# A graph layer with experts on one Trainium2 core: 15 of every 64 columns of attention rows made on the chip, from 12

## The chip, the cores and the metric

The kernel runs on 1 core of one Trainium2 chip. The metric is the device time of the whole kernel in microseconds: the median of several runs. A profile is one execution of its own, recorded by the hardware. The core's engines are TensorE (PE, matmuls; PEld is its weight load), VectorE (DVE), ScalarE (ACT), GpSimd (POOL) and SyncE (SP, which only issues DMAs). Each has its own stream of instructions and they meet at semaphores.

## The reference, cut to what matters

There are 6250 nodes of 256 features and 100000 edges. A layernorm, a graph convolution and a linear attention come first. Then comes a mixture of 4 experts, whose gate is a graph attention (GAT) over 131072 edges:

```python
h = (x_flat @ W_gat).reshape(M, HEADS, NUM_EXPERTS)          # 4 x 4 = 16 values a node
e = leaky_relu(a_src[src] + a_dst[dst], 0.2)                 # a_src, a_dst: 4 heads each
ee = exp(e - segment_max(e, dst)[dst])
alpha = ee / (segment_sum(ee, dst)[dst] + 1e-16)
agg = segment_sum(h[src] * alpha[:, :, None], dst) + b_gat
scores = layernorm(agg).reshape(M, HEADS, NUM_EXPERTS).mean(1)
# the two best experts of a node, weighted by a softmax of their scores
out = sum_e g_e * (gelu(x @ W1[e] + b1[e]) @ W2[e] + b2[e])
```

For every edge the kernel needs the row of 16 values `h` of its source node, and that source's 4 scores.

## The kernel before

The span has four parts. Up to about 285 us the convolution's edges are sorted by target and the nodes are normalised. Up to about 1465 us GpSimd gathers the convolution's messages (832 indirect DMAs) while TensorE adds them. Up to about 1550 us the layernorm and the 24 GAT values of a node are made (`hrow`: 49 blocks of 128 nodes, stored to `gat_rows` in DRAM too). The GAT stage follows, up to about 2660 us, and behind it a tail that merges the sums, makes the gates and adds up the experts' outputs.

In the GAT stage the sorted edges lie as 128 partitions by 1024 columns. They are worked in `NCH` = 16 chunks of `CW` = 64 columns. A column is 128 edges, one a partition, and needs 128 rows of 24 values in the buffer `R` (two of them, by turns). They come in two ways:

- **Fetched.** GpSimd issues one indirect DMA a column (line 552), `FETCHED` = 52 of a chunk, in order and with nothing between them. Before chunk c it waits for `chunk_done` of chunk c - 2, since that chunk's sum has to be over before the buffer is filled again.
- **Made.** The last `MADE` = 12 columns of a chunk. TensorE spreads the low 7 bits of the sources of two columns over all partitions (`spread_lo`, L1692), VectorE turns them into one-hots (L1008), TensorE multiplies these with `hrow` in two halves of 25 and 24 blocks (`make_rows`, L1705), VectorE multiplies each half with a mask of the high bits (`pick_rows`, L1026) and reduces over the 49 blocks (L1034). The halves take three PSUM banks by turns: a half's matmul waits until the half three before it has been taken (`made_taken`). Later VectorE makes the 4 scores of all made columns of the chunk at once (`score_made`, L1039, L1041).

Beside this run the experts, in units of one expert of one block: 16 units in chunk 0 and 12 in each of the other 15. A unit is `hidden` (TensorE, 16 matmuls as the profile counts, L1474), four gelus (ScalarE, L1380), `outputs` (TensorE, L1680) and `keep_expert` (VectorE, L944). The order is written out by hand and is alike on TensorE and VectorE: in unit i TensorE issues the next unit's `hidden`, this unit's `outputs` and then, if i < 12, column i of the chunk. VectorE keeps the unit's output, picks its column and takes one step of `sum_chunk` of the chunk before. The steps are: mask and scores (unit 0), scans of the target's scores (1), the wait for all gathered rows and the logits (2, beginning at L975), differences (3), the product of the whole chunk (4, L993), and 20 scans in fours of five (5 to 8, L999), after which L1002 signals `chunk_done`. The last chunk's sum is taken behind the last unit, and the tail follows it.

SyncE stores outputs and sums. Once the last unit is kept it issues 12 reloads of expert outputs (512 KB each), then the stores of the last two sums. GpSimd's 49 gathers of the tail wait for those stores.

Of the kernel before, what the change touches and what calls it, by code (L numbers as in the profile page):

```python
# [23 lines left out]
NB = -(-N // P)  # L24
# [6 lines left out]
NE, F = 4, 512  # L31
# [35 lines left out]
NCH = W // CW  # L67
R_BUFS = 2
FIRST_EXPERTS, EXPERTS = 4, 3
MADE = 12  # L70
FETCHED = CW - MADE
PAIRS = NCH * MADE // 2
HALVES = ((0, 25), (25, NB))
assert FIRST_EXPERTS + (NCH - 1) * EXPERTS == NB and MADE <= EXPERTS * NE
KEPT = 12
STORED = NB - KEPT
Y_RING, Y_EARLY = 13, 12
# [10 lines left out]
SCALED = sum(BY_DVE, [])  # L88
RELOADED = [t for t in sum(COMBINE, []) if t < STORED]
assert sorted(sum(COMBINE, [])) == list(range(NB))  # L90


class Carve:
# [14 lines left out]
class Steps:  # L108
# [12 lines left out]
    def do(self, ins):  # L121
        self.did(ins)
        self.settle()
# [37 lines left out]
def layer(nc, io):  # L161
    ctx = ExitStack()
    with ctx:
# [65 lines left out]
        keep = lasting.take(W)  # L229
        made_lo, made_hi = (lasting.take(NCH * MADE, F16) for _ in range(2))  # L230
        in_b = Carve(work, work_words, lasting.at)
# [47 lines left out]
        neg = in_k.take(CW)  # L279
        hi_mask = in_k.take(MADE * NB, F16)  # L280
        y_keep = [acc[:, i * NE * D:(i + 1) * NE * D] for i in range(KEPT)]
# [305 lines left out]
        def _(dve):  # L587
# [190 lines left out]
            def derive_segments():  # L778
# [22 lines left out]
                chosen = gidx.rearrange("p (c j) -> p c j", j=CW)[:, :, FETCHED:]  # L801
                low_m = low_g[:, 0:NCH * MADE]
                for to, op, by in ((made_lo, ALU.bitwise_and, P - 1), (made_hi, ALU.logical_shift_right, 7)):
# [59 lines left out]
            for g in range(GROUPS):  # L863
                for k in range(G):
# [25 lines left out]
                    if g >= SEARCH_AT:  # L890
                        i = (g - SEARCH_AT) * G + k
# [112 lines left out]
            def made_onehots(k):  # L1004
                dve.wait_ge(lo_spread, k + 1)
                if k >= 2:
                    dve.wait_ge(made_psum, 4 * (k - 1))
                V.tensor_scalar(made_oh[k % 2], ps[:, 7, 0:2 * P], tcol[:, 0:1], None, ALU.is_equal  # L1008
                                ).then_inc(made_oh_ready, 1)
# [10 lines left out]
            def pick_rows(c, i):  # L1020
                n = c * MADE + i
                if n % 2 == 0 and n // 2 + 1 < PAIRS:
                    made_onehots(n // 2 + 1)
                for h, (a, b) in enumerate(HALVES):
                    dve.wait_ge(made_psum, 2 * n + h + 1)
                    ins = V.tensor_tensor(picked3[:, :, a:b],  # L1026
                                          ps[:, 4 + (2 * n + h) % 3, 0:(b - a) * HW].rearrange("p (t r) -> p r t", r=HW),
                                          hi_mask[:, i * NB + a:i * NB + b].rearrange("p (x t) -> p x t", x=1
                                                                                     ).broadcast_to((P, HW, b - a)),
                                          ALU.mult)  # L1030
                    ins.then_inc(made_taken, 1)
                at = (FETCHED + i) * ROW
                dve.wait_ge(made_taken, 2 * n + 2)
                do(V.tensor_reduce(R[c % R_BUFS][:, at:at + HW], picked3, AX.X, ALU.add))  # L1034
# [10 lines left out]
            for c in range(NCH):  # L1045
                summing = sum_chunk(c - 1) if c else iter(())
                mask_chunk(c)
                for i in range((FIRST_EXPERTS if c == 0 else EXPERTS) * NE):
                    keep_expert(u + i // NE, i % NE)
                    if i < MADE:  # L1050
                        pick_rows(c, i)
                    next(summing, None)
                u += FIRST_EXPERTS if c == 0 else EXPERTS
                for _ in summing:
                    pass
# [407 lines left out]
        def _(pe):  # L1463
# [131 lines left out]
            def select_rows(b, h):  # L1595
# [8 lines left out]
                ins.then_inc(rows_found, 1)  # L1604

            turn_at = {place_of(step) + TURN_LAG: i for i, (step, _) in enumerate(TURNS)}
            pe.wait_ge(att_in, 32)
            pe.wait_ge(wp_in, 16)
# [89 lines left out]
            def make_rows(n):  # L1698
                if n % 2 == 0 and n // 2 + 1 < PAIRS:
                    spread_lo(n // 2 + 1)  # L1700
                pe.wait_ge(made_oh_ready, n // 2 + 1)
                for h, (a, b) in enumerate(HALVES):
                    if 2 * n + h >= 3:
                        pe.wait_ge(made_taken, 2 * n + h - 2)
                    M(ps[:, 4 + (2 * n + h) % 3, 0:(b - a) * HW], made_oh[n // 2 % 2][:, n % 2 * P:(n % 2 + 1) * P],  # L1705
                      hrow3[:, a:b, 0:HW], start=True, stop=True).then_inc(made_psum, 1)
# [5 lines left out]
            for c in range(NCH):  # L1712
                for i in range((FIRST_EXPERTS if c == 0 else EXPERTS) * NE):
                    n = u * NE + i
                    if n + 1 < NB * NE:
                        hidden((n + 1) // NE, (n + 1) % NE)
                    outputs(n // NE, n % NE)
                    if i < MADE:
                        make_rows(c * MADE + i)
                u += FIRST_EXPERTS if c == 0 else EXPERTS  # L1720

            pe.wait_ge(tails_ready, 1)
# [66 lines left out]
```

## Time and profile before

| | us |
|---|---|
| time, median of 3 runs | 2804.92 (2801.25 to 2808.64) |
| the profiled execution, its own time | 2811.98 |
| its span, first to last instruction | 2810.2 |
| PE busy | 2136.3 (76%) |
| PEld busy | 1637.8 (58%) |
| DVE busy | 2041.7 (73%) |
| ACT busy | 934.0 (33%) |
| POOL busy | 1816.5 (65%) |
| chain that ended last, shares of the span | POOL 39%, PE 18%, DVE 17%, issue 16%, DMA 6%, ACT 3% |

Busy shares are averages over stages of different kinds. The chain is followed back from the last instruction: at each step to what released it, or to the instruction before it on its engine. "Issue" is time in which an engine waited for nothing that the profile shows; between two gathers of GpSimd it is 0.3 us each. The granted clock is that of TensorE, as a share of 2.4 GHz.

### The profile page before, as it was taken

Reading aid. Unit: us, or ns where it says so; the run is one execution under the profiler, and the core shown is the slowest. Engines: PE = TensorE matmul, PEld = TensorE weight load, DVE = VectorE, ACT = ScalarE, POOL = GpSimd, SP = SyncE. Lnnn points to the kernel's source line nnn. Section 1 sums busy time; section 2 is a strip of 40 time slices with the busy share of each in tenths; the row PEclk is TensorE's granted clock in tenths of the full one; section 3 lists DMA queues with packets and bytes.
Section 4 is the critical chain, followed back from the end, with each engine's and each line's share of the span. In section 5 each row is a group of like instructions: output and inputs, shape, how many; then the busy total and the mean of one; then the engine's idle time right before and its main releaser. Section 6 shows DMA issues by size and latency. Waiting matters only on the chain.

```text
span 2810.2 us, 35151 instructions
## 1 busy us (share of the span) xinstructions
PE 2136.3 (76%) x10305; PEld 1637.8 (58%) x10305; DVE 2041.7 (73%) x4324; ACT 934.0 (33%) x2608; POOL 1816.5 (65%) x1799
## 2 busy tenths in 40 slices
PE   0774677777776666666668999899988899999358
PEld 0333455455554544544447888777777777777256
DVE  8588877777777777777766467676667777777574
ACT  4641233333333333333336222222222222222155
POOL 0000777777777776666655777777777777777560
PEclk9986778888888899999995999999999999999669
DMA  5331333333333333333334112222222221111334
GB/s 173 115 118 47 92 101 103 104 107 105 104 105 104 107 109 105 105 104 105 104 107 144 36 41 58 46 46 46 46 46 46 51 48 38 23 23 23 127 114 166
DMA packets 149596, 238.26 MB, mean 85 GB/s; under 512 B 44008, under 2 KB 109276, under 8 KB 149152
## 3 DMA queue, kind: packets, MB, share of 16 engines
q0 software_dynamic: 69728, 120.10, 18.1%
q1 hardware_dynamic: 79680, 115.90, 12.0%
q8 instruction: 87, 1.43, 0.2%
q14 instruction: 101, 0.83, 0.1%
HBM read 175.39 MB, written 60.45 MB: 84 GB/s over the span
## 4 chain that ended last, share of the span: by engine, by line
POOL 39%; PE 18%; DVE 17%; issue 16%; DMA 6%; ACT 3%; ACTq 1%; DVEq 0%; POOLq 0%
POOL work L552 36%; DMA work<-messages,work 6%; PE ps L1535 6%; PE ps L1474 5%; DVE work L725 4%; DVE acc L610 3%; DVE acc L611 2%; PE ps L1752 2%; POOL first_target_terms L569 2%; ACT acc L1316 1%; PE ps L1602 1%; PE ps L1487 1%; ACT acc L1246 1%; PE ps L1735 1%; DVE x_sb L776 1%
## 5 line engine op out<-in xcount | busy, mean ns | idle before, releaser
L552 POOL DMA_INDIRECT work<-messages,work x832 | 885.7, 1065 | 570.2 <-DVE signal_word L711 278.7
L552 POOL DMA_INDIRECT work<-gat_rows,work x832 | 821.7, 988 | 253.6 <-issue 253.6
L1535 PE MATMUL ps<-work 128*128 128x256 f32 x1664 | 558.9, 440 | 155.7 <-DMA work<-messages,work 117.8
L1316 ACT ACTIVATE acc<-work 128x256 f32 x832 | 346.6, 417 | 793.3 <-DVE work L725 732.8
L725 DVE SCALAR_TENSOR_TENSOR work<-work,ps 128x256 f32<-128x256 f32 x831 | 397.2, 478 | 251.6 <-PE ps L1535 226.9
L1535 PEld LDWEIGHTS ps<-work 128*128 128x128 f32 x1664 | 311.2, 212 | 313.7 <-DMA work<-messages,work 210.1
L1380 ACT ACTIVATE work<-ps,b_col 128x128 f32<-128x128 f32 x784 | 224.1, 369 | 657.4 <-PE ps L1474 657.2
L1474 PEld LDWEIGHTS ps<-acc,work 128*128 128x128 f32 x3136 | 399.9, 200 | 55.0 <-issue 7.9
L1474 PE MATMUL ps<-acc,work 128*128 128x128 f32 x3136 | 399.2, 283 | 0.0
L1680 PE MATMUL ps<-work 128*128 128x256 f32 x1568 | 372.0, 380 | 0.8 <-ACT work L1380 0.8
L1705 PE MATMUL ps<-hrow,work 128*128 128x400 f32 (+1 forms) x768 | 302.5, 514 | 80.0 <-DVE work L1026 80.0
L1474 PE MATMUL ps<-work 128*128 128x256 f32 (+1 forms) x980 | 230.1, 369 | 145.2 <-DVE x_sb L776 76.2
L1680 PEld LDWEIGHTS ps<-work 128*128 128x128 f32 x1568 | 284.2, 191 | 31.8 <-ACT work L1380 1.0
L1474 PEld LDWEIGHTS ps<-work 128*128 128x128 f32 x980 | 171.4, 207 | 202.0 <-issue 94.0
L1705 PEld LDWEIGHTS ps<-hrow,work 128*128 128x128 f32 x768 | 140.1, 194 | 145.5 <-DVE work L1026 88.3
L1026 DVE TENSOR_TENSOR work<-ps,work 128x400 f32<-128x400 f32 (+1 forms) x384 | 209.9, 562 | 19.2 <-PE ps L1705 10.5
L1034 DVE TENSOR_REDUCE work<-work 128x16 f32<-128x784 f32 x192 | 186.2, 970 | 6.6
L944 DVE TENSOR_TENSOR work<-ps,work 128x256 f32<-128x256 f32 x148 | 62.6, 423 | 125.1 <-PE ps L1680 121.8
L975 DVE TENSOR_TENSOR work<-work 128x256 f32<-128x256 f32 x16 | 12.6, 789 | 163.0 <-DMA work<-gat_rows,work 163.0
L714 DVE TENSOR_TENSOR work<-iota_h,work 128x1024 f32<-128x1024 f16 x104 | 127.5, 1226 | 0.0
L1474 PE MATMUL ps<-acc 128*128 128x512 f32 x196 | 102.6, 651 | 0.0
L999 DVE TENSOR_TENSOR_SCAN work<-work 128x64 f32<-128x64 f32 x320 | 94.5, 367 | 2.1
(293 smaller groups left out, 2460.4 us busy)
## 6 DMA issues: line engine op xcount, KB each, us to landing
experts_out<-work SPq DMA_DIRECT2D x37, 512.0 KB, 2.7
work<-experts_out SPq DMA_DIRECT2D x37, 512.0 KB, 6.1
work<-messages,work POOLq DMA_INDIRECT x832, 2.8
work<-gat_rows,work POOLq DMA_INDIRECT x832
work<-x_n_t SPq DMA_DIRECT2D x98, 128.0 KB, 2.1
running_sums<-work SPq DMA_DIRECT2D x16, 768.0 KB, 4.6
x_n_t<-acc SPq DMA_DIRECT2D x49, 128.0 KB, 1.8
messages<-acc SPq DMA_DIRECT2D x49, 128.0 KB, 1.7
```

The costliest lines, as they stand in the source:

```text
L552: gp.indirect_dma_start(out=dest, out_offset=None, in_=table, in_offset=bass.IndirectOffsetOnAxis(ap=column, axis=0)).then_inc(arrived, 16)
L714: V.tensor_tensor(oh[g % 2].rearrange("p (a b) -> p a b", b=P), iota_h[:].rearrange("p (a b) -> p a b", a=1).broadcast_to((P, G, P)), dlo[ ...
L725: V.scalar_tensor_tensor(run[n % R_RING], run[(n - 1) % R_RING], same[:, n:n + 1], ps[:, 5 + n % BANKS, 0:D], ALU.mult, ALU.add).then_inc( ...
L999: st.did(V.tensor_tensor_scan(o[:, f], f4[:, h], x, o_old[:, f, CW - 1:CW] if c else 0.0, ALU.mult, ALU.add))
L1026: ins = V.tensor_tensor(picked3[:, :, a:b], ps[:, 4 + (2 * n + h) % 3, 0:(b - a) * HW].rearrange("p (t r) -> p r t", r=HW), hi_mask[:, i * ...
L1034: do(V.tensor_reduce(R[c % R_BUFS][:, at:at + HW], picked3, AX.X, ALU.add))
L1316: A(acc[:, bass.ds(at, D)], run[n % R_RING], ACT.Copy).then_inc(conv_kept, 1)
L1380: ins = A(hT[n % 2][:, c * P:(c + 1) * P], ps[:, n % 2, c * P:(c + 1) * P], ACT.Gelu, bias=b1_col[:, e * FC + c:e * FC + c + 1])
L1474: ins = M(out, left[c], right[c], start=(c == 0), stop=(c == C - 1))
L1535: M(ps[:, 5 + n % BANKS, 0:D], oh[n // G % 2][:, n % G * P:(n % G + 1) * P], rows[n % ROWS_RING], start=True, stop=True).then_inc(conv_psu ...
L1680: ins = M(ps[:, 2 + n % 2, 0:D], hT[n % 2][:, f * P:(f + 1) * P], w2[:, (e * FC + f) * D:(e * FC + f + 1) * D], start=(f == 0), stop=(f == ...
L1705: M(ps[:, 4 + (2 * n + h) % 3, 0:(b - a) * HW], made_oh[n // 2 % 2][:, n % 2 * P:(n % 2 + 1) * P], hrow3[:, a:b, 0:HW], start=True, stop=T ...
```

## The change

`MADE` goes from 12 to 15, so `FETCHED` goes from 52 to 49. The columns made are no longer the first units of a chunk, one each, but spread by `made_at(c, i)`: column j of a chunk falls in the unit i for which `i * 15 // units <= j < (i + 1) * 15 // units`. In chunk 0 (16 units) unit 0 has none and the others one each. In the other chunks (12 units) units 3, 7 and 11 have two, the others one. The mask of the high bits and the scores of a chunk's made columns grow with `MADE`. All lines below the new function stand 6 further down (L1026 becomes L1032).

```diff
--- before.py
+++ after.py
@@ -67,11 +67,11 @@
 NCH = W // CW
 R_BUFS = 2
 FIRST_EXPERTS, EXPERTS = 4, 3
-MADE = 12
+MADE = 15
 FETCHED = CW - MADE
 PAIRS = NCH * MADE // 2
 HALVES = ((0, 25), (25, NB))
-assert FIRST_EXPERTS + (NCH - 1) * EXPERTS == NB and MADE <= EXPERTS * NE
+assert FIRST_EXPERTS + (NCH - 1) * EXPERTS == NB
 KEPT = 12
 STORED = NB - KEPT
 Y_RING, Y_EARLY = 13, 12
@@ -88,6 +88,12 @@
 SCALED = sum(BY_DVE, [])
 RELOADED = [t for t in sum(COMBINE, []) if t < STORED]
 assert sorted(sum(COMBINE, [])) == list(range(NB))
+
+
+def made_at(c, i):
+
+    units = (FIRST_EXPERTS if c == 0 else EXPERTS) * NE
+    return range(i * MADE // units, (i + 1) * MADE // units)
 
 
 class Carve:
@@ -1047,8 +1053,8 @@
                 mask_chunk(c)
                 for i in range((FIRST_EXPERTS if c == 0 else EXPERTS) * NE):
                     keep_expert(u + i // NE, i % NE)
-                    if i < MADE:
-                        pick_rows(c, i)
+                    for j in made_at(c, i):
+                        pick_rows(c, j)
                     next(summing, None)
                 u += FIRST_EXPERTS if c == 0 else EXPERTS
                 for _ in summing:
@@ -1715,8 +1721,8 @@
                     if n + 1 < NB * NE:
                         hidden((n + 1) // NE, (n + 1) % NE)
                     outputs(n // NE, n % NE)
-                    if i < MADE:
-                        make_rows(c * MADE + i)
+                    for j in made_at(c, i):
+                        make_rows(c * MADE + j)
                 u += FIRST_EXPERTS if c == 0 else EXPERTS
 
             pe.wait_ge(tails_ready, 1)
```

GpSimd, the GAT stage: `work<-gat_rows` is the gather of one column, `first_row` a single gather ahead of them, `running_sums` the tail's. Before:

```order
L552 DMA first_row<-gat_rows,first_i 128x24
L552 DMA work<-gat_rows,work 128x24 x832
L552 DMA work<-running_sums,endrow_i 128x24 x49
```

Now:

```order
L558 DMA first_row<-gat_rows,first_i 128x24
L558 DMA work<-gat_rows,work 128x24 x784
L558 DMA work<-running_sums,endrow_i 128x24 x49
```

Three gathers of each chunk are gone, and nothing else moved on this engine.

VectorE, unit 3 of chunk 5 and the start of unit 4: L944 keeps an output, L1008 is a one-hot, L1026 twice and L1034 pick a column, L983 to L989 are the sum's step. Before:

```order
L944 TENSOR_TENSOR work<-ps,work 128x256
L1026 TENSOR_TENSOR work<-ps,work 128x16x25
L1026 TENSOR_TENSOR work<-ps,work 128x16x24
L1034 TENSOR_REDUCE work<-work 128x16
L983 TENSOR_TENSOR work<-work 128x256
L985 TENSOR_TENSOR work<-work 128x4
L988 TENSOR_TENSOR work<-work 128x4x63
L989 TENSOR_TENSOR work<-work 128x256
L944 TENSOR_TENSOR work<-ps,work 128x256
```

Now, with each line 6 further down:

```order
L950 TENSOR_TENSOR work<-ps,work 128x256
L1014 TENSOR_SCALAR work<-ps,tcol 128x256
L1032 TENSOR_TENSOR work<-ps,work 128x16x25
L1032 TENSOR_TENSOR work<-ps,work 128x16x24
L1040 TENSOR_REDUCE work<-work 128x16
L1032 TENSOR_TENSOR work<-ps,work 128x16x25
L1032 TENSOR_TENSOR work<-ps,work 128x16x24
L1040 TENSOR_REDUCE work<-work 128x16
L989 TENSOR_TENSOR work<-work 128x256
L991 TENSOR_TENSOR work<-work 128x4
L994 TENSOR_TENSOR work<-work 128x4x63
L995 TENSOR_TENSOR work<-work 128x256
```

A second column stands ahead of the same step of the sum, and the one-hot of the pair has come before it.

TensorE, unit 7 of chunk 2 with the units around it: L1474 is `hidden`, L1680 `outputs`, L1692 the spread of a pair, L1705 the two halves of a column. Before:

```order
L1474 MATMUL ps<-acc,work 128x128 x8
L1680 MATMUL ps<-work 128x256 x4
L1705 MATMUL ps<-hrow,work 128x400
L1705 MATMUL ps<-hrow,work 128x384
L1474 MATMUL ps<-acc,work 128x128 x8
L1680 MATMUL ps<-work 128x256 x4
L1692 MATMUL ps<-ident_h,work 128x128 x2
L1705 MATMUL ps<-hrow,work 128x400
```

Now, with two columns between an output and the next `hidden`:

```order
L1480 MATMUL ps<-acc,work 128x128 x8
L1686 MATMUL ps<-work 128x256 x4
L1698 MATMUL ps<-ident_h,work 128x128 x2
L1711 MATMUL ps<-hrow,work 128x400
L1711 MATMUL ps<-hrow,work 128x384
L1711 MATMUL ps<-hrow,work 128x400
L1711 MATMUL ps<-hrow,work 128x384
L1480 MATMUL ps<-acc,work 128x128 x8
L1686 MATMUL ps<-work 128x256 x4
L1698 MATMUL ps<-ident_h,work 128x128 x2
```

The four halves of such a unit follow each other with nothing between them; the units around it are as before.

## Rows read from the trace of the kernel before

**Rows 1.** The page's part 5, two groups: line, engine, work, count | busy, mean ns | idle before, releaser
```profile
L552 POOL DMA_INDIRECT work<-gat_rows,work x832 | 821.7, 988 | 253.6 <-issue 253.6
...
L1034 DVE TENSOR_REDUCE work<-work 128x16 f32<-128x784 f32 x192 | 186.2, 970 | 6.6
```

**Rows 2.** The table by stretch: start:end length, busy us (count) of each engine, PEclk, DMA share, GB/s
```profile
1570.00:1704.40 134.40, 134.40 (x804) 113.50 (x803) 83.95 (x162) 35.69 (x117) 102.52 (x105) 1.00 0.20 47
2041.00:2108.00 67.00, 61.69 (x348) 51.30 (x348) 47.66 (x95) 16.93 (x51) 51.16 (x52) 0.95 0.21 48
```

**Rows 3.** VectorE's waits: line <- releaser: us in total, times, longest
```profile
DVE work L975 <- DMA work<-gat_rows,work: 163.0, 15, 25.1
```

**Rows 4.** Two lines of code: duration ns min/median/max, first to last start; forms
```profile
L552 POOL DMA_INDIRECT work<-gat_rows,work x832: 940/944/3252, 1570.0 to 2644.0; - x167
...
L975 DVE TENSOR_TENSOR work<-work x16: 786/789/793, 1642.2 to 2646.4; 128x256 f32<-128x256 f32 x16
```

**Rows 5.** GpSimd in time: start, length, engine, line, work [idle before <- releaser]
```profile
1984.73 2.49 POOL L552 DMA_INDIRECT work<-gat_rows,work  x1 [0.30 <-issue]
...
2604.04 0.94 POOL L552 DMA_INDIRECT work<-gat_rows,work  x1 [0.30 <-issue]
...
2643.99 0.94 POOL L552 DMA_INDIRECT work<-gat_rows,work  x1 [0.30 <-issue]
```

**Rows 6.** VectorE in time, from the start of one sum over a chunk
```profile
1974.17 0.79 DVE L975 TENSOR_TENSOR work<-work 128x256 f32<-128x256 f32 x1 [10.88 <-DMA work<-gat_rows,work]
...
1976.62 0.43 DVE L944 TENSOR_TENSOR work<-ps,work 128x256 f32<-128x256 f32 x1
...
1983.79 2.72 DVE L993 TENSOR_TENSOR work<-work 128x1024 f32<-128x1024 f32 x1
1986.54 0.42 DVE L944 TENSOR_TENSOR work<-ps,work 128x256 f32<-128x256 f32 x1
...
1988.94 1.52 DVE L999 TENSOR_TENSOR_SCAN work<-work 128x64 f32<-128x64 f32 x5
...
1990.72 0.48 DVE L1008 TENSOR_SCALAR work<-ps,tcol 128x256 f32<-128x256 f32 x1
```

**Rows 7.** TensorE in time: chunk 0, and after a stop in chunk 6 (x is matmuls)
```profile
1554.20 1.99 PE L1680 MATMUL ps<-work 128*128 128x256 f32 x8 [0.79 <-ACT work L1380]
...
1613.27 1.89 PE L1680 MATMUL ps<-work 128*128 128x256 f32 x8
...
1616.78 1.89 PE L1680 MATMUL ps<-work 128*128 128x256 f32 x8
...
1979.02 3.14 PE L1474 MATMUL ps<-acc,work 128*128 128x128 f32 x16
1982.00 1.89 PE L1680 MATMUL ps<-work 128*128 128x256 f32 x8
...
1985.04 1.95 PE L1474 MATMUL ps<-acc,work 128*128 128x128 f32 x16
1986.83 1.89 PE L1680 MATMUL ps<-work 128*128 128x256 f32 x8
...
1991.82 1.89 PE L1680 MATMUL ps<-work 128*128 128x256 f32 x8
```

**Rows 8.** Reloads, a stretch of their burst, and the landing of gathers in 2712:2722
```profile
2616.78 5.92 SPq L474 DMA_DIRECT2D work<-experts_out  x12
...
2635.00:2640.00 5.00, 0.00 (x0) 0.00 (x0) 0.00 (x0) 0.00 (x0) 3.78 (x4) 0.50 0.64 242
...
DMA to landing us min/median/max: 5.1/5.1/5.9
```

**Rows 9.** The end: line that signals a finished sum; first gather and first merge behind it
```profile
L1002 DVE MEMSET signal_word<- x16: 59/59/59, 1672.8 to 2660.1; 128x1 f32 x16
...
2664.93 1.48 POOL L552 DMA_INDIRECT work<-running_sums,endrow_i  x1 [19.99 <-DMA running_sums<-work]
...
2688.84 0.20 DVE L1142 TENSOR_TENSOR work<-work,neg_e 128x40 f32<-128x40 f32 x1 [0.23 <-DVE work L1140]
```

## The prediction

> **What bounds the kernel now.** The chain of waits comes first (its shares stand in the table ahead): GpSimd holds the largest, so the end is set by gathers for much of the span. Next the table by stretch, for the GAT stage (about 1550 to 2645). GpSimd issues 52 gathers a chunk and never waits for a buffer: the line of the gathers shows 832 of them, and all of the idle time before them is "issue", about 0.3 us each [rows 1]. TensorE is busy for nearly all of the first two chunks at a granted clock of 1.00 (2.4 GHz), but for only 61.7 of 67 us in a later one, at 0.95 on the mean [rows 2]. The waits say why: VectorE stands 163.0 us in 15 waits for gathered rows [rows 3], and TensorE, at most a unit and a half ahead of it, stops behind it. So in steady state GpSimd sets the chunk at 67.2 us ((2644.0 - 1570.0) / 831 x 52) [rows 4], and the other two idle some 11 and 5 us of it in that wait. The first of VectorE's 16 sums over a chunk (1642.2) is the one that did not wait; the last began at 2646.4, 2.4 us after the last gather was issued [rows 4]. What follows is fixed to that moment. I therefore work out when this last sum can begin.
>
> **GpSimd: what is removed.** 3 gathers a chunk, 48 in all. In a quiet stretch 32 gathers go from 2604.04 to 2643.99, 1.248 us each [rows 5]; the average over the stage is 1.292. The difference, 0.044 x 832 = 37 us or 2.3 a chunk, is not spread over the gathers: one gather of 2.49 us stands at 1984.73 beside VectorE's product over a whole chunk (L993, 1983.79, 2.72 us) [rows 5, 6]. That product is made once a chunk however many columns are fetched. So I take 48 x 1.248 = 59.9 us, against 48 x 1.292 = 62.0 if the extra time went with the gathers. The last gather then issues at 2644.0 - 59.9 = 2584.1.
>
> The gathers issued while VectorE's reduce of a picked column runs (0.97 us each) would be the loss here: 48 more reduces, and in the worst case each would hold GpSimd for its length, 46.6 us, which leaves only 13. The quiet stretch above can't tell (VectorE idles in most of it), but the mean can: 192 reduces of 0.97 us [rows 1] would be 186 us of delay, and the whole excess over 1.248 is 37. I take nothing. The Trainium skill, SBUF — State Buffer, "Who interferes with whom", says that a VectorE instruction with two inputs in SBUF, or in a two-port mode, can block GpSimd, while one with at most one input there cannot. The product L993 has two, the pick L1026 has one (the other is in PSUM), the reduce one. By the rule the saving is 59.9 and not 62.0, as in the row; by the plain average it would be 62.0.
>
> **TensorE: what is added.** A unit (one expert of one node block) without a column goes from 1613.27 to 1616.78, 3.51 us. Twelve units with one column each go from 1554.20 to 1613.27, 4.92 each; in steady state 1982.00, 1986.83, 1991.82 give 4.91 for the mean of one without and one with the spread of a pair [rows 7]. So a column costs 1.41 us. A chunk becomes 12 x 3.51 + 15 x 1.41 = 63.3 us, against 49 gathers of 1.248 + 2.3 = 63.5 us on GpSimd. The two are level; this balance decides the case. Over the stage: 196 x 3.51 + 240 x 1.41 = 1026.4 us from 1554.2, less the first half of a unit that the end does not need (1.8), gives 2578.8 for TensorE's last matmul. VectorE needs about 5 us more (an estimate from the durations of rows 6: a column and a half 3, scores and scans 2): ready at about 2584. GpSimd's rows come at 2586.5 or later. But the two start unevenly: with the change VectorE reaches the first sum about 4.2 us later than 1642.2 (three columns in chunk 0), GpSimd delivers it at about 1636. From there both advance by the same 63 us, so VectorE arrives late by some 10 us at first and still by some 5 after the last full chunk; its 163.0 us of waits vanish but for the last few, and with them TensorE's stops. A stall also costs a cold start: at 1979.02 the first half-unit after one took 3.14 us where 1.95 (at 1985.04) is usual [rows 7]; the granted clock had fallen while TensorE waited. That 1.2 us a chunk goes too, and I have counted units at 1.00 only.
>
> **VectorE: what is added.** Keep and one column take 2.40 us (1986.54 to 1988.94), a one-hot of a pair 0.48 every other column, so a column costs about 2.06 + 0.20 = 2.26 [rows 6]. VectorE was busy 47.7 us of a chunk [rows 2]; plus 3 x 2.26 and about 0.3 for the wider mask and scores is 54.8, under 63.3. But the sum's steps fall on units 2 to 8, and one of the units with two columns (3, 7, 11) is unit 3. Unit by unit, VectorE less TensorE: unit 2, 2.6 + 2.45 (step 1974.17 to 1976.6) - 4.92 = +0.1; unit 3, 4.9 + 2.0 - 6.3 = +0.5; unit 4, 2.6 + 2.75 - 4.92 = +0.4; units 5 and 6, 2.6 + 1.5 - 4.92 = -0.8 each; unit 7, 4.9 + 1.5 - 6.3 = 0. VectorE falls behind by 1.0 us at most and recovers. In a double unit TensorE's fourth half (three PSUM banks go round) needs the first one taken: it comes 1.97 us after the first started, and the first is taken about 1.65 after (an estimate: some 0.25 to start, 0.42 to keep the output, 0.48 for the one-hot, 0.5 for the pick). So 0.3 us of lag fits at unit 3, where there is 0.1. I take no stall, with 0 to 0.5 us for each of the 45 doubles as the bounds (nothing before shows one). The wait is TensorE's; behind it stand the next experts' matmuls, and ScalarE's gelus behind those.
>
> **Buffers.** GpSimd may refill a buffer when the sum two chunks back is done. In the first that was 1672.8, 30.6 us after its start [rows 4, 9]; with two doubles in between and 10 us of lateness it is some 46 us into a 63.5 us chunk, 17 us of slack: nothing.
>
> **The end.** When the last expert output is kept, SyncE issues 12 reloads of 512 KB at 2616.78, and the DMA engines stay full until about 2640 [rows 8]. Before, this was over before the last gather. Now it runs from about 2580 to 2603 and covers it. Gathers in such a burst land after 5.1 us, to 5.9 [rows 8]; the last one of the stage, in quiet, let the sum begin 2.4 us after its start [rows 4, 5]. Their issue did not slow: the 32 gathers above ran through the burst. So the last rows come 2.7 us later: 2586.5 + 2.7 = 2589.2. The bounds are 0 and 3.5. The chunk's sum ends 13.7 us after its start (2660.1 - 2646.4), so its store goes out at 2603, as the burst ends. The gathers behind that store start at 2664.93 after 20 us of waiting [rows 9]; the merge reads the first ten of them at 2688.84; ten gathers of 1.25 and a landing of 2.4 end at 2679.8, so 9 us of delay would be hidden. TensorE is at 1.2 GHz for the carry matmuls either way, as it idles 43 us before them now and some 20 then.
>
> **Sum.** 2646.4 becomes 2589.2: 57.2 us less. The profiled execution took 2811.98 (span 2810.2) and would take 2755. The median of three is 2804.92, 7 us under it; there I forecast 2804.9 - 57.2, rounded to **2748**.
>
> **Rivals.**
> 1. *TensorE becomes the bound.* It stands level with GpSimd, so anything that slows it shows. If the granted clock stays at 0.95 as in the steady stretches, the 1.2 us a chunk stays: 15 x 1.2 = 18 us, the sum begins at 2602, 2761. If each double stalls 0.5 us, 45 x 0.5 = 22 us: 2606, 2765. For it: 3 us of margin. Against it: the first two chunks ran 134 us at 1.00 [rows 2], and TensorE kept its pace of 4.83 and 4.99 to a unit from 1982.00 on, while VectorE trailed it: a unit's outputs were done at 1983.9 and kept at 1986.54 [rows 6, 7].
> 2. *Doubles serialise (slower than before).* The double's second column needs banks that VectorE frees, in unit 3 in the middle of its heaviest steps. If TensorE had to wait out a whole VectorE column (2.5 us) at each of the 45 doubles, the sum would begin at 2584 + 112 = 2696, 50 us later than now: 2855. It is a loss from 62 / 45 = 1.4 us a double on. Against it: the three banks above.
> 3. *GpSimd's extra time goes with the gathers* (62.0), and the burst does not touch the last gather: 2743.
> 4. *GpSimd is held by the added reduces:* 13 us saved, 2792. The rows speak against it.
> That the change does nothing can be left out: the order has 784 gathers and 15 columns a chunk.
>
> **Chances.** Forecast, with its tie of both engines (2743 to 2756), 0.66; rival 1, 0.20; rival 3 or better, 0.07; rival 4 with a few us of another loss, ending within 0.3% of now, 0.02; rival 2, 0.05. About 0.3% (8 us) is what a measurement of this kernel tells from nothing. Faster 0.93, same 0.02, slower 0.05. Range 2742 to 2768: the low end is rival 3 with a us of scatter, the high end rival 1 with both its prices in part.
>
> **What would show it.** Right: 784 gathers, their first to last start about 1014 us apart; L981 (L975 before) waiting only at the last one or two chunks; TensorE at 1.00 over the whole stage, 63.3 us a chunk; no stall at the lines of the picks; the last sum near 2589. Wrong: TensorE idle behind VectorE inside chunks (rivals 1, 2); GpSimd waiting for a finished sum; gathers of 1 to 2 us beside reduces; the merge waiting for its gathers.

## The result, and the profile after

The changed kernel takes 2760.7 us (2759.1 to 2763.7, 4 runs) against 2806.8 beside it (2801.3 to 2813.2, 4 runs): a ratio of 0.9833 (0.9815 to 0.9851), 46 us less. The forecast was 2748, 57 us less, with a range of 2742 to 2768. The profiled executions took 2811.98 and 2759.7.

The changed kernel's page, the groups that answer to [rows 1]; L1711 are the matmuls of the made columns:

```profile
L558 POOL DMA_INDIRECT work<-gat_rows,work x784 | 784.9, 1001 | 238.9 <-issue 238.9
...
L1711 PE MATMUL ps<-hrow,work 128*128 128x400 f32 x960 | 357.4, 500 | 0.5 <-DVE work L1032 0.5
```

GpSimd still never waits for a buffer: all its idle time in the stage is the 0.3 us of issue. Its mean gather is 1001 ns, where it was 988. TensorE stands half a microsecond in all behind VectorE at its made columns.

The table by stretch, the same two as in [rows 2]:

```profile
1570.00:1704.40 134.40, 134.40 (x786) 111.31 (x785) 94.44 (x178) 34.08 (x111) 102.10 (x107) 1.00 0.20 46
2041.00:2108.00 67.00, 67.00 (x389) 54.84 (x387) 58.37 (x116) 17.29 (x53) 51.38 (x52) 1.00 0.21 48
```

TensorE is busy through the later stretch too, and its granted clock stays at 1.00 where it was 0.95. VectorE has gone from 47.7 to 58.4 us of 67 (a chunk of 63.2 us leaves room for part of the next in that stretch).

The gathers of the stage, and the start of a sum over a chunk (L981, which was L975), with what it waited for, as in [rows 4]:

```profile
L558 POOL DMA_INDIRECT work<-gat_rows,work x784: 940/945/2592, 1567.8 to 2590.3; - x196
...
L981 DVE TENSOR_TENSOR work<-work x16: 785/791/792, 1644.2 to 2595.5; 128x256 f32<-128x256 f32 x16
...
  DMA work<-gat_rows,work: 17.3, 2
```

The 163.0 us of VectorE's waits [rows 3] are 17.3, nearly all of it in front of the last sum. The 783 steps from first to last gather take 1022.5 us; before, 831 took 1074.0.

The waits of the stage and of the tail behind it:

```profile
POOL work L558 <- DMA running_sums<-work: 22.7, 1, 22.7
DVE work L981 <- DMA work<-gat_rows,work: 17.3, 2, 16.5
```

TensorE in time around unit 3 of chunk 1, and its last matmuls of the stage:

```profile
1660.30 1.89 PE L1686 MATMUL ps<-work 128*128 128x256 f32 x8
...
1665.30 1.89 PE L1686 MATMUL ps<-work 128*128 128x256 f32 x8
1667.03 1.48 PE L1711 MATMUL ps<-hrow,work 128*128 128x400 f32 x4
1668.35 0.28 PE L1698 MATMUL ps<-ident_h,work 128*128 128x128 f16 x2
1668.46 1.54 PE L1711 MATMUL ps<-hrow,work 128*128 128x400 f32 x4
1669.83 1.95 PE L1480 MATMUL ps<-acc,work 128*128 128x128 f32 x16
1671.62 1.68 PE L1686 MATMUL ps<-work 128*128 128x256 f32 x7
...
2571.44 2.80 PE L1711 MATMUL ps<-hrow,work 128*128 128x400 f32 x8
```

From 1665.30 to 1671.62 goes a unit with two columns: 6.32 us, and 5.00 for the unit ahead of it (1660.30 to 1665.30). These are 3.51 + 2 x 1.41 and, within 0.01, the longer of the units with one column in [rows 7]; TensorE does not wait between the halves, and only the spread of the next pair (L1698) stands between the two columns.

The end: the reloads (SPq), GpSimd's last gather, VectorE's last scans ahead of the last sum, the sum itself (L981), and the first merge that reads gathered sums:

```profile
2572.26 6.31 SPq L480 DMA_DIRECT2D work<-experts_out  x12
...
2590.33 0.94 POOL L558 DMA_INDIRECT work<-gat_rows,work  x1 [0.30 <-issue]
...
2577.94 1.08 DVE L977 TENSOR_TENSOR_SCAN work<-work,ad_last 128x64 f32<-128x64 f32 x4
2595.50 0.79 DVE L981 TENSOR_TENSOR work<-work 128x256 f32<-128x256 f32 x1 [16.48 <-DMA work<-gat_rows,work]
...
2637.69 0.20 DVE L1148 TENSOR_TENSOR work<-work,neg_e 128x40 f32<-128x40 f32 x1
```

This execution began its first gather 2.2 us earlier than the one before (1567.8 against 1570.0), by nothing that the change touches: over the 14 profiles here it lies between 1560.3 and 1572.4. So I count from there. The last sum began 1076.4 us after the first gather and now begins 1027.7 after: **48.7 us less, of 57.2 forecast**. The 8.5 that are missing are GpSimd's: its stretch shrank by 51.5 us and not by 59.9. Where they went shows in GpSimd's gathers:

```profile
1943.90 0.94 POOL L558 DMA_INDIRECT work<-gat_rows,work  x1 [0.30 <-issue]
1945.15 0.95 POOL L558 DMA_INDIRECT work<-gat_rows,work  x1 [0.30 <-issue]
1946.40 1.38 POOL L558 DMA_INDIRECT work<-gat_rows,work  x1 [0.30 <-issue]
1948.09 0.95 POOL L558 DMA_INDIRECT work<-gat_rows,work  x1 [0.30 <-issue]
```

and in VectorE's instructions beside them:

```profile
1943.97 1.04 DVE L1032 TENSOR_TENSOR work<-ps,work 128x400 f32<-128x400 f32 x2
1945.04 0.97 DVE L1040 TENSOR_REDUCE work<-work 128x16 f32<-128x784 f32 x1
1946.04 0.93 DVE L1018 TENSOR_TENSOR work<-iota_h,work 128x735 f16<-128x735 f16 x1
...
1948.04 1.20 DVE L1032 TENSOR_TENSOR work<-ps,work 128x400 f32<-128x400 f32 x2
```

The gather at 1946.40 takes 1.38 us and not 0.94. It stands beside L1018, the mask of a chunk, which has both inputs in SBUF. The gather at 1945.15, beside a reduce (L1040), and those beside picks (L1032, one input in PSUM) take 0.94 or 0.95. To see all of it I took each gather of the stage that was over 0.975 us, its excess over 0.945, and put it down to the instruction with two inputs in SBUF that overlapped it most. us lost, by that instruction:

| kernel | L993 product | L983, L988 differences | L975 logits | mask | scores, scans, rest | sum |
|---|---|---|---|---|---|---|
| before | 23.9 | 4.2 | 3.0 | 2.6 | 2.6 | 36.3 |
| changed (15 made) | 23.6 | 6.8 | 1.4 | 6.7 | 5.7 | 44.2 |
| changed, once more | 23.9 | 7.3 | 0.9 | 6.9 | 5.4 | 44.4 |
| second columns in units 2 to 4 | 35.4 | 4.4 | 1.9 | 1.4 | 4.3 | 47.4 |
| mask made twice | 31.2 | 4.3 | 0.4 | 8.2 | 4.4 | 48.5 |
| no mask | 22.0 | 2.2 | 2.7 | none | 4.5 | 31.4 |
| 14 made | 25.5 | 4.1 | 3.3 | 0.0 | 2.2 | 35.1 |

(Lines by their numbers in the kernel before.) The changed kernel loses 7.9 us more, which is most of what the sum lacked. Of it 4.1 are the mask's, 2.6 the differences' and 3.1 those of scores and scans; the logits' fell by 1.6, and the product's did not move.

### The profile page after: what moved, and what is told of

Its sections match the earlier page's. It is cut to its first block, busy times and chain, and to the rows that moved or that the text cites. A ratio compares the mean times of both kernels' runs of the same rounds, so it can differ in the third digit from the quotient of the medians.

```text
span 2757.5 us, 35848 instructions
## 1 busy us (share of the span) xinstructions
PE 2169.0 (79%) x10545; PEld 1649.3 (60%) x10545; DVE 2151.3 (78%) x4492; ACT 933.3 (34%) x2608; POOL 1777.1 (64%) x1751
## 4 chain that ended last, share of the span: by engine, by line
POOL 37%; PE 19%; DVE 17%; issue 16%; DMA 7%; ACT 3%; ACTq 1%; DVEq 0%; POOLq 0%
POOL work L558 35%; PE ps L1541 6%; DMA work<-messages,work 6%; PE ps L1480 6%; DVE work L731 4%; DVE acc L616 3%; DVE acc L617 2%; POOL first_target_terms L575 2%; PE ps L1758 2%; ACT acc L1322 1%; PE ps L1493 1%; PE ps L1608 1%; ACT acc L1252 1%; PE ps L1741 1%; DVE x_sb L782 1%
## 5 line engine op out<-in xcount | busy, mean ns | idle before, releaser
L558 POOL DMA_INDIRECT work<-gat_rows,work x784 | 784.9, 1001 | 238.9 <-issue 238.9
L1480 PEld LDWEIGHTS ps<-acc,work 128*128 128x128 f32 x3136 | 382.6, 193 | 51.2
L1480 PE MATMUL ps<-acc,work 128*128 128x128 f32 x3136 | 383.4, 276 | 0.0
L1711 PE MATMUL ps<-hrow,work 128*128 128x400 f32 x960 | 357.4, 500 | 0.5 <-DVE work L1032 0.5
L1686 PEld LDWEIGHTS ps<-work 128*128 128x128 f32 x1568 | 283.0, 190 | 31.4 <-ACT work L1386 0.9
L1032 DVE TENSOR_TENSOR work<-ps,work 128x400 f32<-128x400 f32 x480 | 259.6, 561 | 21.7 <-PE ps L1711 11.8
L1040 DVE TENSOR_REDUCE work<-work 128x16 f32<-128x784 f32 x240 | 232.8, 970 | 8.3
L1711 PEld LDWEIGHTS ps<-hrow,work 128*128 128x128 f32 x960 | 172.5, 190 | 82.6 <-DVE work L1032 3.5
L616 DVE TENSOR_TENSOR acc<-acc 128x512 f32<-128x512 f32 x132 | 91.3, 692 | 4.6
```

The lines of the kernel that those rows point to most:

```text
L558: gp.indirect_dma_start(out=dest, out_offset=None, in_=table, in_offset=bass.IndirectOffsetOnAxis(ap=column, axis=0)).then_inc(arrived, 16)
L616: st.did(V.tensor_tensor(to_lo, lo_, hi_[:, :, ::-1] if mirrored else hi_, ALU.min))
L1032: ins = V.tensor_tensor(picked3[:, :, a:b], ps[:, 4 + (2 * n + h) % 3, 0:(b - a) * HW].rearrange("p (t r) -> p r t", r=HW), hi_mask[:, i * ...
L1480: ins = M(out, left[c], right[c], start=(c == 0), stop=(c == C - 1))
L1686: ins = M(ps[:, 2 + n % 2, 0:D], hT[n % 2][:, f * P:(f + 1) * P], w2[:, (e * FC + f) * D:(e * FC + f + 1) * D], start=(f == 0), stop=(f == ...
```

## The experiments

Theory A: GpSimd's issue is held by VectorE's instructions with two inputs in SBUF, and how much each costs depends on where in a gather it begins (its phase, below). Before, VectorE waited for GpSimd's last row in 15 of 16 chunks, so each of these sums began at the same point of GpSimd's stream; now it does not. Rival B: the 8 us are a chance of one execution. Rival C: they go with the number of gathers, or with VectorE's load as such.

**The change once more.**

> The changed kernel once more, timed beside the others of this call. Both theories: the last sum over a chunk begins some 1027 us after the first gather of the GAT stage, 2760 us. Theory A (GpSimd's issue is held by VectorE's instructions with two inputs in SBUF, and loses 44 us in this kernel where it lost 36 before) expects the first to last gather start again near 1022 us, within 2. Rival B (the 8 us are a chance of that one execution) expects it nearer to the 1014 of the sum, or spread by 5 us or more from one profile to another.

Measured: 2759.7 us (2758.3 to 2768.1), ratio 0.9833 (0.9813 to 0.9854).

```profile
L558 POOL DMA_INDIRECT work<-gat_rows,work x784: 940/944/2592, 1569.8 to 2592.1; - x196
```

1022.3 us from first to last gather, where it was 1022.5. Rival B is out: an execution repeats its held gathers, and the table's parts, to a few tenths.

**Without the mask.** The comparison goes into the pick.

> The mask of the high bits, one instruction a chunk with both inputs in SBUF (0.93 us), is gone. The comparison is folded into the pick: (block number == high bits of the column) x PSUM, one instruction with one SBUF input and one PSUM input as before. The high bits are held in 32 bits, so the work buffer is 64 words larger. Theory A: the 6.7 us that gathers beside the mask lost go, so the last gather starts about 1016 us after the first, and the kernel takes some 6 us less than the changed kernel, 2754. Rival C (the extra time goes with the gathers or with VectorE's load as such): no change of the gathers, 2760. Should the folded pick be longer than the product by over 0.1 us, VectorE falls back in double units and TensorE shows stops.

```diff
-                mask_chunk(c)
-   ins = V.tensor_tensor(picked3[:, :, a:b], <half in PSUM>, hi_mask[<column i>], ALU.mult)
+   ins = V.scalar_tensor_tensor(picked3[:, :, a:b], iota_f[<blocks a to b>], made_hi[:, n:n + 1],
+                                <half in PSUM>, ALU.is_equal, ALU.mult)
```

Measured: 2752.4 us, ratio 0.9804 (0.9787 to 0.9821), against 0.9833 for the change timed beside it (0.9813 to 0.9854; the two intervals just overlap).

```profile
L557 POOL DMA_INDIRECT work<-gat_rows,work x784: 940/944/2609, 1565.0 to 2574.3; - x196
```

The stretch is 1009.3 us, 13 less than the changed kernel's where 6.7 were expected: the mask's loss is gone, and the differences' fell from 7 to 2 with the new phase. The folded pick takes 0.62 us and not 0.56, which TensorE does not notice. The direction was right and the size was half of what came.

**The mask twice.**

> The mask of a chunk is made twice in a row, with the same result. Theory A: one or two more gathers a chunk stand beside it and GpSimd loses up to 0.9 us a chunk more, 7 to 14 us over the stage; the last gather starts 1029 to 1036 us after the first, 2767 to 2774. Rival C: VectorE has about 9 us of room in a chunk, so nothing moves: 1022, 2760.

```diff
                 mask_chunk(c)
+                mask_chunk(c)
```

Measured: 2764.0 us (2761.6 to 2765.6), ratio 0.984 (0.982 to 0.986); 1568.6 to 2594.8, 1026.2 us, 4 more than with one mask. Both limits of theory A (7 and 14) were too high. The extra loss does not even stand at the mask (8.2 against 6.9) but at the product (31.2 against 23.9), which now begins elsewhere in a gather. The time alone does not tell this from no change.

**The second columns where VectorE is busiest.**

> The second columns of chunks 1 to 15 fall in units 2, 3 and 4, where VectorE's steps of the sum are longest, and not in 3, 7 and 11. My account of VectorE's lag: unit 2 adds 1.0, unit 3 0.5, unit 4 1.3, so it trails by nearly 3 us at unit 4 and TensorE stops for 1 to 2 us a chunk; TensorE's last matmul comes 15 to 30 us later than 2574, which passes the 11 us that it is ahead of GpSimd by: 2762 to 2780. The rival that the spread is worth nothing: TensorE without stops, 2760.

```diff
-    return range(i * MADE // units, (i + 1) * MADE // units)
+    if c == 0:
+        return range(i * MADE // units, (i + 1) * MADE // units)
+    extra = lambda k: min(max(k - 2, 0), 3)
+    return range(i + extra(i), i + 1 + extra(i + 1))
```

Measured: 2759.9 us (2759.4 to 2763.3), the same as the change. The waits, and the outputs' matmuls from first to last:

```profile
PE ps L1714 <- DVE work L1035: 9.6, 29, 0.5
...
DVE work L984 <- DMA work<-gat_rows,work: 4.9, 1, 4.9
...
L1689 PE MATMUL ps<-work x1568: 379/379/483, 1550.5 to 2587.7; 128*128 128x256 f32 x196
```

TensorE does stop: 29 listed waits of up to 0.5 us, and 1037.2 us from first to last output, 18.1 more than the changed kernel's 1019.1 (1552.1 to 2571.2). This is within the 15 to 30 that I gave. Only 9.6 of the 18.1 are listed as waits; where the rest stands I have not found. The kernel's time was expected at 2762 to 2780 and does not show it: VectorE had 16.5 us in hand at the end and not 11; here it waits only 4.9 there. So the spread over units 3, 7 and 11 keeps TensorE without stops, and at 15 columns that is not yet worth time.

**Only the spread, with 12 columns.**

> Only the second half of the change: 12 columns made as before, spread by the new rule. In chunks 1 to 15 the rule gives one column to each of the 12 units, as before; only in chunk 0 do they fall on other units. GpSimd still issues 832 gathers and sets the pace. Both theories: as before, 2807, and VectorE's waits for gathered rows stay near 163 us. If the spread had a worth of its own, chunk 0 alone could show it, under 2 us.

```diff
-MADE = 15
+MADE = 12
```

Measured: 2811.9 us (10 runs) beside 2812.9 (15 runs), ratio 0.9993 (0.9984 to 1.0003). VectorE waits 159.1 us for rows, in 15 waits. The spread alone is worth nothing; all of the gain is the three columns.

**14 columns.**

> 14 columns made, 50 fetched. 16 gathers of 1.248 us more than with 15: 20 us. TensorE's chunk is 42.1 + 19.7 = 61.9 us against GpSimd's 62.4 + 2.3 to 2.8. Theory A: VectorE waits for rows again in the later chunks, so it is locked to GpSimd once more and the time lost beside its instructions goes back towards 36 us; 2772 to 2780, the last gather 1037 to 1043 us after the first. Rival C (loss in proportion to gathers, 1.304 each): 1043 and 2781.

Measured: 2771.6 us, ratio 0.985 (0.9834 to 0.9866).

```profile
L558 POOL DMA_INDIRECT work<-gat_rows,work x800: 943/947/3251, 1569.0 to 2603.9; - x160
...
DVE work L981 <- DMA work<-gat_rows,work: 53.8, 12, 17.4
```

VectorE waits for rows in 12 of 16 chunks again. The mask, though longer than before the change (0.87 us), costs GpSimd nothing: it begins 0.02 to 0.24 us into a gather in every chunk and is over before the next one begins. The loss is back at 35.1 us. The gathers take 1034.9 us, 2 less than my lower limit. This speaks for the phase: 14 and 15 columns have the same kinds and nearly the same numbers of VectorE's instructions, and differ by 9 us in what GpSimd loses.

**16 columns.**

> 16 columns made, 48 fetched. GpSimd's last gather comes some 20 us earlier, but TensorE has 16 columns of 1.41 us more, 22.6, and had 11 us to spare at the end with 15 (last matmul 2574, VectorE ready 2579, sum begun at 2595.5). So TensorE sets the end: the last sum begins at about 2579 + 22.6 = 2602, 6 us later than with 15: 2766 (2760 to 2772). VectorE never waits for rows. If stops appear in the four double units, more.

Measured: 2778.3 us (2768.4 to 2778.8), ratio 0.9874 (0.9859 to 0.9889).

```profile
POOL work L558 <- DVE signal_word L1008: 29.1, 10, 3.1
...
PE ps L1711 <- DVE work L1032: 7.9, 15, 0.5
...
L1686 PE MATMUL ps<-work x1568: 379/379/483, 1544.5 to 2597.0; 128*128 128x256 f32 x196
...
L981 DVE TENSOR_TENSOR work<-work x16: 787/790/793, 1640.1 to 2604.8; 128x256 f32<-128x256 f32 x16
```

The profiled execution is the fastest of the four (2768.4 us): its first gather began at 1560.3, 7.5 us earlier than the changed kernel's. The median of 2778.3 lies above the 2772 that I gave as the limit. TensorE sets the end, as expected, and the chain now runs the other way round: GpSimd waits 29.1 us in 10 waits for a finished sum (L1008) before it may fill a buffer. VectorE waits for no row. The last sum begins 1044.5 us after the first gather, 16.8 later than with 15 and not 6: TensorE's outputs take 1052.5 us from first to last, 33.4 more than with 15, where 16 columns of 1.41 make 22.6. Listed waits of 7.9 us in the double units are part of the difference; some 3 us remain unexplained.

**Reloads behind the last sum.**

> The change as it is, but SyncE issues the 12 early reloads (and the thirteenth) only behind the store of the last sum. In the changed kernel the last gather lands 5.2 us after its start, in the burst of these reloads. Theory (landing in the burst): the last sum begins 2.4 us after the last gather, 2.8 earlier; the store before GpSimd's wait is free of the burst too; the reloads run in the 45 us between the last sum and the first use of them and stay hidden: 2756 to 2758. Rival: the reloads are late for the combination of outputs or delay the gathers of the tail, 2760 to 2770.

```diff
-                    if u == NB:
-                        <wait for the stores of outputs>, then load_y(n) for n in range(Y_EARLY)
             store_sums(NCH - 1)
+            <wait for the stores of outputs>, then load_y(n) for n in range(Y_RING)
```

Measured: 2760.6 us (2760.1 to 2764.3), ratio 0.9811 (0.9798 to 0.9825).

```profile
L555 POOL DMA_INDIRECT work<-gat_rows,work x784: 942/947/3332, 1570.1 to 2596.6; - x196
...
L978 DVE TENSOR_TENSOR work<-work x16: 785/790/793, 1646.3 to 2599.1; 128x256 f32<-128x256 f32 x16
```

The sum now begins 2.5 us after the last gather, where it was 5.2 in the changed kernel: the landing is as expected. But GpSimd's stretch is 1026.5 us, 4 longer than in the changed kernel: it lost 46.9 us beside VectorE here (2.7 more), and every gather took some 2 ns longer (942/947 against 940/945). The reloads are waited for by nobody longer than before. The time is not the 2756 to 2758 of the theory but in the rival's range, though not by the rival's cause. Against the kernel before on the same chip it is 0.2% better than the change had been on its own, within the two intervals: no gain can be claimed from this run alone.

**The kernel without the mask again, and with late reloads.**

> The kernel without the mask once more, as the base of this call. 784 gathers again in 1009 us from first to last start, within 2, and 7 us faster than the changed kernel: ratio to before 0.980 to 0.981.

Measured: 2749.1 us, ratio 0.9793 (0.9773 to 0.9814).

```profile
L557 POOL DMA_INDIRECT work<-gat_rows,work x784: 940/944/2605, 1568.3 to 2577.4; - x196
...
L980 DVE TENSOR_TENSOR work<-work x16: 785/790/792, 1644.5 to 2584.6; 128x256 f32<-128x256 f32 x16
```

> Without the mask, and with all early reloads behind the store of the last sum. In the kernel without the mask the last sum began 7.3 us after the start of the last gather, VectorE having waited 5.1 us; in quiet that was 2.4. Theory (the burst of reloads delays the landing): VectorE is ready at about 2.2 us after the last gather's start, so the sum begins 4.5 to 5 us earlier, and the kernel takes 3 to 5 us less. Rival: reloads that start 25 us later are waited for by the combination of outputs, or the gathers of the tail land late in their burst; no gain or a loss of up to 10 us.

Measured: 2745.2 us (2740.0 to 2749.5), ratio 0.9773 (0.9753 to 0.9792).

```profile
L554 POOL DMA_INDIRECT work<-gat_rows,work x784: 940/944/2605, 1562.8 to 2572.0; - x196
...
L977 DVE TENSOR_TENSOR work<-work x16: 785/790/793, 1639.1 to 2574.5; 128x256 f32<-128x256 f32 x16
```

1009.1 and 1009.2 us of gathers. The last sum begins 7.2 us behind the last gather with early reloads, in the thick of their burst, and 2.5 with late ones: 4.6 us less to the sum, 3.9 in the median. The two intervals overlap, the landing itself is clear. This is the fastest kernel of the study: 2.3% under the kernel before, 0.6% under the changed one by the ratios.

**A twin pair.** One VectorE instruction is added at the start of chunks 1 to 15 of the kernel without the mask, once with one input in SBUF and once with two.

> Without the mask, but from chunk 1 on VectorE begins each chunk with a reduce of the picked rows (128x784, 0.97 us, one input in SBUF) whose result is not used: some length of VectorE in the mask's place, of the kind that the columns add. Theory A (only instructions with two inputs in SBUF hold GpSimd): the gathers beside it keep 0.94 us; the stage moves only by the phase of the others, 1009 us within 5. Rival C (VectorE's load as such holds it): as with the mask, 1022.

```diff
+                if c:
+                    do(V.tensor_reduce(z_both[:, 0:HW], picked3, AX.X, ALU.add))
```

The added instruction and the gathers, with the reduce:

```profile
L1047 DVE TENSOR_REDUCE work<-work x15: 969/970/970, 1633.7 to 2520.0; 128x16 f32<-128x784 f32 x15
...
L557 POOL DMA_INDIRECT work<-gat_rows,work x784: 940/944/2604, 1572.4 to 2581.2; - x196
```

> The twin of the run with the reduce: the same place and nearly the same length, but a product of two inputs in SBUF (128x784, some 0.9 us; its result is not used). Theory A: one gather in each of 15 chunks is held beside it for up to 0.9 us, 7 to 14 us in all; 1016 to 1023 us. Rival C: the same as with the reduce, within 2 us.

```diff
+                if c:
+                    do(V.tensor_tensor(picked, picked, picked, ALU.mult))
```

The same two lines with the product:

```profile
L1047 DVE TENSOR_TENSOR work<-work x15: 974/975/1037, 1632.6 to 2518.8; 128x784 f32<-128x784 f32 x15
...
L557 POOL DMA_INDIRECT work<-gat_rows,work x784: 940/944/3100, 1570.9 to 2585.0; - x196
```

Both added instructions take 0.97 us. With the reduce GpSimd's stretch is 1008.8 us (1009.1 without either), with the product 1014.1: 5.3 us for 15 products, 0.35 us each. The kernels take 2752.1 us (ratio 0.9795) and 2757.7 (0.9818; 0.9797 to 0.9839). So length is not what holds GpSimd; two inputs in SBUF are. The two added instructions also differ in what they write (16 elements a partition against 784), but a pick writes 384 or 400 in 0.56 us, and the 3793 gathers of the 14 profiles that begin during a pick take 0.94 to 0.96 us. Rival C is out in both its forms. But again my size was too high: 0.35 us is a third of the product's length.

**What the phase does.** No further kernel was run for this; it is read from the traces of the 14 profiled kernels, the one before among them. Here are two products of a chunk (L993 in the kernel before), each with the gather in which it begins and the one behind. First without the mask, once more:

```profile
2288.73 0.94 POOL L557 DMA_INDIRECT work<-gat_rows,work  x1 [0.30 <-issue]
2289.98 2.60 POOL L557 DMA_INDIRECT work<-gat_rows,work  x1 [0.31 <-issue]
...
2289.14 2.71 DVE L998 TENSOR_TENSOR work<-work 128x1024 f32<-128x1024 f32 x1
```

Then with the added product, in another chunk:

```profile
2038.01 0.94 POOL L557 DMA_INDIRECT work<-gat_rows,work  x1 [0.30 <-issue]
2039.26 3.10 POOL L557 DMA_INDIRECT work<-gat_rows,work  x1 [0.30 <-issue]
...
2038.93 2.71 DVE L998 TENSOR_TENSOR work<-work 128x1024 f32<-128x1024 f32 x1
```

A gather already running when the product begins keeps its 0.94 us. The next one is held, and ends 0.72 or 0.73 us after the product (0.67 to 0.73 in all 14 profiles). So the cost grows with the time from the start of the running gather to the start of the product:

| the product begins, us into a gather | mostly in | one product costs, us |
|---|---|---|
| 0.02 to 0.03 | about every other chunk without the mask | 1.25 to 1.27 |
| 0.28 to 0.32 | before, in 14 of 15 chunks | 1.52 to 1.55 |
| 0.34 to 0.42 | the changed kernel, about every other chunk | 1.59 to 1.66 |
| 0.78 to 0.79 | mask twice | 2.02 to 2.04 |
| 1.06 to 1.16 | second columns in units 2 to 4 | 2.30 to 2.40 |

Of the 210 products, 209 cost that time plus 1.23 to 1.25 us. Shorter instructions do the same: the gather held by a mask or by the added product ends 0.81 or 0.82 us after it, and one that is over before the next gather begins costs nothing. The other side holds too: of 11044 gathers (first and last of each profile left out) 8656 begin while VectorE runs nothing with two inputs in SBUF, and none of these takes over 0.97 us. This gives the mask's 4.1 us in two parts. Twelve of its gathers are held for 0.93 us of mask and not 0.77, an estimated 1.9 us. The rest is the phase: the mask began anywhere in a gather before, and begins about 0.9 or 1.2 us into one in 12 of 15 chunks now.

## Why the prediction was right or wrong, point by point

- **What bounds the kernel** was right: GpSimd's gathers set each chunk before, and VectorE's and TensorE's waits were its shadow. 12 columns spread otherwise change nothing, 14 give part of the gain.
- **GpSimd's term was too large by 8 us.** The step that failed is "that product is made once a chunk however many columns are fetched. So I take 48 x 1.248 = 59.9". The base of 1.248 us held. What I took as fixed, 2.3 us a chunk, was 2.8. I had found that the excess stands beside VectorE's instructions with two inputs in SBUF, and then held its amount to be a property of them. It also depends on where in a gather they begin, and the change took away the wait that had fixed this for the steps of the sum. That the product, the largest of them, costs what it did (23.9 and 23.6 us) is luck: it now begins 0.2 to 0.4 us into a gather and not at 0.3, while the same product cost 35.4 in another order. The Trainium skill, SBUF — State Buffer, "Who interferes with whom", has the rule that picks out the instructions, those with two SBUF inputs against a GpSimd instruction that reads SBUF, and the twin pair agrees with it: 5.3 us against none. It also says that whichever of the two begins first has the shared ports for its whole instruction and blocks the other. For a gather behind a product the traces agree: it ends 0.72 us after the product. For a product behind a gather they do not: it takes 2.71 to 2.73 us whether it begins 0.02 or 1.16 us after the gather's start, and here the measurement decides.
- **The mask** I had counted on VectorE (0.3 us with the scores) and not on GpSimd, though it too has both inputs in SBUF and grew from 588 to 735 elements. It cost GpSimd 6.7 us where it had cost 2.6, about half of the difference by its length and half by where it begins.
- **The added reduces and picks** hold GpSimd for nothing, as taken: gathers beside them keep 0.94 us, and the run with one reduce more a chunk took 1008.8 us.
- **TensorE's unit** was right to 0.01 us: 6.32 for a double. From its first outputs to its last matmul it took 1022.1 us (1552.1 to 2574.2) against 1024.6 forecast. The granted clock of 1.00, which I had counted, came with the end of the stops.
- **No stall in doubles** was right: 0.5 us in the stage. With 16 columns, or with the doubles in units 2, 3 and 4, stops appear.
- **Buffers**: no wait for a finished sum at 15, as worked out. At 16 columns it appears, behind a late TensorE.
- **The end**: the last row landed 5.2 us after its gather against 2.4 before, 2.8 later where I had 2.7. GpSimd waited 22.7 us for the sums' store and not 20.0, and the first merge followed the last sum by 42.2 us against 42.4 before [rows 4, 9]: hidden. TensorE idled 35.3 us ahead of the carry matmuls and not some 20, again without effect.
- **The rivals.** TensorE did not become the bound at 15; the 3 us of margin that I gave it were 16.5, as GpSimd came later and TensorE earlier. The measured 2760.7 lies outside the forecast's own 2743 to 2756 and next to the 2761 of this rival, but by another mechanism; that it is inside the range of 2742 to 2768, whose upper part was meant for TensorE's stops, is in that part luck. The doubles did not serialise. GpSimd's extra time went neither with the gathers nor was it fixed.
- **The sum**: 57.2 forecast, 48.7 measured from first gather to last sum. The medians say 46 with an interval of 5 us each way, so the remaining 2.6 can't be told from nothing.

## What to carry to other kernels

When a wait between two engines goes away, the places where they get in each other's way move too: an overhead that looks constant per round may be constant only because the wait fixed the phase. Before more work is put beside a gather loop on GpSimd, look which VectorE instructions read two operands from SBUF, and fold them into ones that read PSUM or a scalar: here one such fold was worth a further 0.3 to 0.4%. And when two engines are brought level, measure one step beyond: 16 columns gave about a quarter of the gain back.

## What the runs showed of the hardware that was not expected

- A product of 128x784 with both inputs in SBUF (0.975 us) delayed GpSimd's indirect DMAs by 0.35 us on the mean, a reduce of the same size (0.970 us) by nothing.
- An indirect DMA already issuing when such an instruction begins was not delayed; the next one was held until the instruction ended, and ended 0.72 us behind the 2.71 us product, 0.81 or 0.82 behind the mask and the 0.975 us product.
- Where the 0.975 us product began some 0.03 us before a gather (3 of 15 in the run with it), the gather kept its 0.94 us and the product took 1.04: there GpSimd went first, at a cost of 0.06 us to VectorE.
- The same 2.7 us product (L993) cost GpSimd 22 to 35 us over 15 chunks in different kernels, by its phase.
- An indirect DMA issued in a burst of 512 KB reloads lands 5.2 us after its start, and up to 7.2 before its reader could go on, against 2.3 to 2.5 in quiet; its issue keeps its 0.94 us.
